# Routed expert products with the weights held and the tokens streamed, weight slices copied to fixed slots, and routing rows normalized by GpSimd

## The edit

- The two up products of a tile swap operands: each 128x128 block of the weight is stationary and the tile's 128 token columns move, so that the result is already transposed. The four transposes back (`pe_gT`) and their copy (`copyT`) are gone; GELU and the product write `gl` in the form that `pe_down` takes as stationary.
- The expert's w1 slice is copied by ScalarE and its w2 slice by VectorE to two fixed slots each (in `ymask` and `ctx_in`). Both engines now read the expert's number at run time.
- GpSimd writes the normalized routing rows, chunk by chunk, during the second attention, where VectorE wrote all of them after it. TensorE transposes the first two chunks among the last steps of the attention.
- The scatters wait for the positions (`pos`) alone, not for the tile table as well, and `update(0)` of the shared expert stands behind the routing.

```diff
@@ -281,8 +281,9 @@
         rowx_token = rowx_words.bitcast(U32).rearrange("p (b w) -> p b w", w=RW)[:, :, P:RW]
         xs = sb("xs", [P, 2, P])
         gl = tws
-        gT = ymask[:].rearrange("p u b d -> p u (b d)")
         yo = sb("yo", [P, 2, P])
+        w1_now = ymask[:].rearrange("p u b d -> p u (b d)")
+        w2_now = ctx_in[:].rearrange("p u b d -> p u (b d)")
         ygath = tbuf[:].rearrange("p k (b d) -> p (k b) d", d=P)
         rows_dram = dram("rows_dram", [NX, P, RW])
         y_dram = dram("y_dram", [(B + NX) * P, P])
...
         s_rl = [item("s_rl_even", 16), item("s_rl_odd", 16)]
-        s_xtp, s_xs, s_h, s_gl, s_g, s_gtp, s_gt, s_o, s_yo = (
-            item(f"s_moe_{k}") for k in ("xtp", "xs", "h", "gl", "g", "gtp", "gt", "o", "yo"))
+        s_w1n, s_w2n = item("s_moe_w1_copied"), item("s_moe_w2_copied")
+        s_xtp, s_xs, s_h, s_h2, s_gl, s_g, s_o, s_yo = (
+            item(f"s_moe_{k}") for k in ("xtp", "xs", "h", "h2", "gl", "g", "o", "yo"))
...
                 elif l == 1:
                     pool_rstd_chunk(pool, n, c)
+                    moe_rows_pool(pool, c)
                 else:
...
                 dve.tensor_tensor(xc, xc, bank[3][:], ALU.add).then_inc(s_su, 1)
-            for c in range(NC):
-                rstd_ready(dve, norm(st), c)
-                for b in range(c * CB, (c + 1) * CB):
-                    ins = dve.tensor_scalar(rowx[:, b, 0:P], x_sb[:, b, :], mv[:, b, 0:1], rstd[:, b:b + 1],
-                                            ALU.subtract, ALU.mult)
-                ins.then_inc(s_xn, 1)
...
             mul(4)
-            update(0)
             s = tiles
...
             ch.step(dve.tensor_reduce(rs[:, 5, :], a, AX.X, ALU.add))
-            dve.tensor_copy(pos[:], rs[:, 5, :])
+            dve.tensor_copy(pos[:], rs[:, 5, :]).then_inc(s_dve1, 1)
 
             x3 = rx[:].rearrange("p (j e) -> p j e", e=NE)
             ch.step(dve.tensor_tensor(x3, C["tile_no"].unsqueeze(2).broadcast_to([P, NX, NE]), over(e1, NX), ALU.is_ge))
             tj = rt[:, 7].rearrange("p b e -> p (b e)")[:, 0:NX]
             ch.step(dve.tensor_reduce(tj, x3, AX.X, ALU.add))
             dve.tensor_scalar(etab[:], tj, float(NE - 1), None, ALU.min).then_inc(s_dve1, 1)
+            update(0)
             for g in range(6, NC * FK):
                 mul(g)
-                if g % FK == 0:
+                if g > FK and g % FK == 0:
                     update(g // FK - 1)
             update(NC - 1)
 
+        def moe_columns_pe(pe, c):
+            t = tjob(ST_MOE, c)
+            pe.wait_ge(s_xn, past(t - NC))
+            pe.wait_ge(s_xT, past(t - 2))
+            for k in range(CB):
+                mm = pe.transpose(bank[c % 2][:, k * P:(k + 1) * P], rowx[:, c * CB + k, 0:P], ident)
+            mm.then_inc(s_tr, 1)
+
+        def moe_first_columns_pe(pe):
+            for c in range(2):
+                moe_columns_pe(pe, c)
+
         def moe_shared_pe(pe):
             st = ST_MOE
...
-                mm.then_inc(s_tr, 1)
 
             def logits(c):
                 pe.wait_ge(s_xT, past(tjob(st, c)))
@@ -1708,17 +1710,17 @@
                 c, f = g // FK, g % FK
                 pe.wait_ge(s_sg, past(g - 2))
                 pe.wait_ge(s_sm, past(g - 2))
+                if g < 2:
+                    pe.wait_ge(s_xup, past(upd(ST_ATT[1], B - 2 + g)))
                 xc = xcols[:, c * CW:(c + 1) * CW]
                 pe.matmul(bank[4 + g % 2][:], wmoe[:, NE, f * P:(f + 1) * P], xc, start=True, stop=True)
                 pe.matmul(bank[6 + g % 2][:], wmoe[:, NE, FF + f * P:FF + (f + 1) * P], xc, start=True, stop=True).then_inc(s_sh, 1)
-            columns(0)
-            columns(1)
             logits(0)
             up(0)
-            columns(2)
+            moe_columns_pe(pe, 2)
             logits(1)
             up(1)
...
 
-        def pe_up(pe, n, e):
+        def pe_up(pe, n):
             u = n % 2
             pe.wait_ge(s_xs, past(n))
             pe.wait_ge(s_gl, past(n - 2))
             pe.wait_ge(s_g, past(n - 2))
-            pe.matmul(bank[u][:], xs[:, u, :], wslice(e, 0, FF), start=True, stop=True)
-            pe.matmul(bank[2 + u][:], xs[:, u, :], wslice(e, FF, FF), start=True, stop=True).then_inc(s_h, 1)
-
-        def pe_gT(pe, n):
-            u = n % 2
+            for ps, w, ready, done in ((bank[u], w1_now, s_w1n, s_h), (bank[2 + u], w2_now, s_w2n, s_h2)):
+                pe.wait_ge(ready, past(n))
+                for f in range(FK):
+                    mm = pe.matmul(ps[:, f * P:(f + 1) * P], w[:, u, f * P:(f + 1) * P], xs[:, u, :], start=True, stop=True)
+                mm.then_inc(done, 1)
+
+        def pe_down(pe, n, e):
             pe.wait_ge(s_g, past(n))
-            pe.wait_ge(s_gt, past(n - 2))
-            for f in range(FK):
-                mm = pe.transpose(bank[4 + u][:, f * P:(f + 1) * P], gl[:, u, f * P:(f + 1) * P], ident)
-            mm.then_inc(s_gtp, 1)
-
-        def pe_down(pe, n, e):
-            pe.wait_ge(s_gt, past(n))
             pe.wait_ge(s_yo, past(n - 1))
             for f in range(FK):
-                mm = pe.matmul(bank[7][:, 0:P], gT[:, n % 2, f * P:(f + 1) * P], wslice(e, 2 * FF + f * P, P),
+                mm = pe.matmul(bank[7][:, 0:P], gl[:, n % 2, f * P:(f + 1) * P], wslice(e, 2 * FF + f * P, P),
                                start=(f == 0), stop=(f == FK - 1))
...
             moe_shared_down_pe(pe, NC - 1)
-            pe_up(pe, 0, e[0])
+            pe_up(pe, 0)
             pe.wait_ge(s_su, past(NC - 1))
-            for j in range(NX + 1):
+            for j in range(NX):
                 if j + 1 < NX:
-                    pe_up(pe, j + 1, e[j + 1])
+                    pe_up(pe, j + 1)
                 if j + 2 < NX:
                     pe_tileT(pe, j + 2)
-                if j > 0:
-                    pe_down(pe, j - 1, e.pop(j - 1))
+                pe_down(pe, j, e.pop(j))
                 if j + 2 < NX:
                     e[j + 2] = expert(pe, j + 2)
-                if j < NX:
-                    pe_gT(pe, j)
 
         def act_tile(act, n):
...
             act.wait_ge(s_h, past(n))
-            act.wait_ge(s_gtp, past(n - 2))
+            act.wait_ge(s_o, past(n - 2))
...
                 gelu(g)
+            act.wait_ge(s_dve1, DVE1["route"])
+            act.wait_ge(s_w5e, 16 * len(loads5e))
+            e = {n: expert(act, n) for n in range(2)}
+            for n in range(2):
+                act_weights(act, n, e.pop(n))
             act_tile(act, 0)
             act_tile(act, 1)
+            e[2] = expert(act, 2)
             act_gelu(act, 0)
             for j in range(NX - 1):
+                if j + 2 < NX:
+                    act_weights(act, j + 2, e.pop(j + 2))
                 act_gelu(act, j + 1)
                 if j + 2 < NX:
                     act_tile(act, j + 2)
+                if j + 3 < NX:
+                    e[j + 3] = expert(act, j + 3)
+
+        def act_weights(act, n, e):
+            act.wait_ge(s_h, past(n - 2))
+            act.activation(w1_now[:, n % 2, :], wslice(e, 0, FF), ACT.Copy).then_inc(s_w1n, 1)
+
+        def dve_weights(dve, n, e):
+            dve.wait_ge(s_h2, past(n - 2))
+            dve.tensor_copy(w2_now[:, n % 2, :], wslice(e, FF, FF)).then_inc(s_w2n, 1)
 
         def moe_dve(dve):
             def mul(n):
                 dve.wait_ge(s_gl, past(n))
+                dve.wait_ge(s_h2, past(n))
                 dve.tensor_tensor(gl[:, n % 2, :], gl[:, n % 2, :], bank[2 + n % 2][:], ALU.mult).then_inc(s_g, 1)
-
-            def copyT(n):
-                dve.wait_ge(s_gtp, past(n))
-                dve.wait_ge(s_o, past(n - 2))
-                dve.tensor_copy(gT[:, n % 2, :], bank[4 + n % 2][:]).then_inc(s_gt, 1)
 
             def down(n):
 
@@ -1850,15 +1858,21 @@
                 if n >= 2:
                     dve.wait_ge(s_placed[n % 2], 16 * (n // 2))
                 dve.tensor_copy(yo[:, n % 2, :], bank[7][:, 0:P]).then_inc(s_yo, 1)
+            dve.wait_ge(s_dve1, DVE1["route"])
+            dve.wait_ge(s_w5e, 16 * len(loads5e))
+            e = {n: expert(dve, n) for n in range(2)}
+            for n in range(2):
+                dve_weights(dve, n, e.pop(n))
+            e[2] = expert(dve, 2)
             mul(0)
-            mul(1)
-            copyT(0)
             for j in range(NX):
                 if j + 2 < NX:
-                    mul(j + 2)
+                    dve_weights(dve, j + 2, e.pop(j + 2))
+                if j + 1 < NX:
+                    mul(j + 1)
+                if j + 3 < NX:
+                    e[j + 3] = expert(dve, j + 3)
                 down(j)
-                if j + 1 < NX:
-                    copyT(j + 1)
 
         def moe_update(dve, ch, c):
...
 
+        def moe_rows_pool(pool, c):
+
+            pool.wait_ge(s_st, past(2 * (2 * (B + CB - 1) + 1) + 1))
+            for b in range(c * CB, (c + 1) * CB):
```

(23 more changed lines are left out.)

## The computation

```python
def _L2_ffn_ref(x, w1s, w2s, w3s, W1, W2, W3, Wg):      # HIDDEN 128, INTER 512, 8 experts
    def geglu(x, w1, w2, w3):
        return jax.nn.gelu(x @ w1, approximate=False) * (x @ w2) @ w3
    xf = x.reshape(-1, C)                                # x is layernorm(x)
    shared = geglu(xf, w1s, w2s, w3s)
    idx = jnp.argmax(xf @ Wg, axis=-1)
    final = jnp.zeros_like(xf)
    for e in range(N_EXPERTS):
        y = geglu(xf, W1[e], W2[e], W3[e])
        final = final + jnp.where((idx == e)[:, None], y, 0.0)
    return (shared + final).reshape(B, T, C)
```

## Where the time went without the edit

| | before |
|---|---|
| median of 3 runs | 686.38 us (683.61 to 686.43) |
| the profiled execution, its span | 680.67 us, 678.7 us |
| PE busy, PE weight loads busy | 554.8 us (82%), 341.4 us (50%) |
| DVE, ACT, POOL busy | 432.6 us (64%), 329.0 us (48%), 137.6 us (20%) |
| from the last attention update (369.22 us) to the first scatter (403.23 us) | 34.0 us |
| 16 scatters (L1904), one | 969 ns busy, 1.26 us apart |
| shared expert's last group ends, first tile's transpose starts | 424.3 us, 427.46 us |
| expert loop, first product to last output evicted | 433.6 to 509.8 us |
| GELU of a tile (L1809, ACT, 128x512), evicted rows (L1804, ACT, 128x128) | 597 ns, 273 ns |
| product of a tile (L1840, DVE), transposed copy (L1845, DVE), output (L1852, DVE) | 689, 690, 285 ns |
| attention bias add on GpSimd (L2121, 128x512 f32) | 1279 ns |

### Profiler output for the unedited kernel

The page is one execution under the profiler, slowest core; times in us unless marked ns, Lnnn a source line. Parts: engine busy times, 40 slices in busy tenths (PEclk is TensorE's granted clock), DMA queues, the critical chain, the costliest instruction groups (busy, mean ns, idle before and its releaser), DMA issues.

```text
span 678.7 us, 14223 instructions
## 1 busy us (share of the span) xinstructions
PE 554.8 (82%) x5262; PEld 341.4 (50%) x5262; DVE 432.6 (64%) x1173; ACT 329.0 (48%) x567; POOL 137.6 (20%) x187
## 2 busy tenths in 40 slices
PE   4876999887897995659997999799982689995686
PEld 3753555575662222236664655566761256663133
DVE  5755899757573658558886263254445578996775
ACT  3663776635434551437774222122210367774787
POOL 3455111111010001600001017023232302221110
PEclk9996999959766998759999699899995779996556
DMA  6399820003399000479103801341107573000001
GB/s 174 80 285 308 171 56 2 3 0 100 100 221 214 1 0 0 109 145 163 57 28 114 286 9 55 67 86 44 44 28 162 113 138 58 29 2 1 0 16 47
DMA packets 46195, 59.71 MB, mean 88 GB/s; under 512 B 9041, under 2 KB 37073, under 8 KB 43825
## 3 DMA queue, kind: packets, MB, share of 16 engines
q1 hardware_dynamic: 42000, 48.03, 29.7%
q0 software_dynamic: 3168, 10.38, 6.0%
q10 hardware_dynamic: 960, 0.40, 0.2%
HBM read 38.91 MB, written 19.88 MB: 87 GB/s over the span
## 4 chain that ended last, share of the span: by engine, by line
PE 51%; DVE 23%; issue 12%; ACT 6%; DMA 4%; POOL 2%; SPq 1%; POOLq 0%; DVEq 0%; ACTq 0%
DVE negm L719 6%; PE chain_ps L693 6%; PE score_ps L655 4%; PE prob_ps L675 3%; PE chain_ps L1776 3%; PE score_ps L1761 3%; PE prob_ps L1762 3%; PE chain_ps L714 3%; PE prob_ps L1497 2%; PE prob_ps L680 2%; PE prob_ps L467 2%; POOL rows_dram L1904 2%; PE chain_ps L709 2%; PE prob_ps L665 2%; DVE xn L1043 2%
## 5 line engine op out<-in xcount | busy, mean ns | idle before, releaser
L719 DVE TENSOR_REDUCE negm<-score_ps 128x8 f32<-128x1024 f32 x96 | 117.4, 1223 | 31.2 <-PE score_ps L655 29.6
L807 ACT ACTIVATE probs<-prob_ps 128x1024 f32<-128x1024 f32 x96 | 95.0, 1023 | 3.4 <-PE prob_ps L680 2.4
L1022 POOL TENSOR_TENSOR rstd<-vareps,neg_half 128x4 f32<-128x4 f32 x24 | 24.9, 1035 | 228.2 <-DVE vareps L776 228.2
L693 PE MATMUL chain_ps<-probs,v_in 128*18 128x128 f32 x1536 | 63.2, 281 | 2.0 <-issue 1.4
L801 ACT ACTIVATE maxrows<-prob_ps 128x512 bf16<-128x512 bf16 x48 | 28.7, 597 | 41.7 <-PE prob_ps L665 41.7
L693 PEld LDWEIGHTS chain_ps<-probs,v_in 128*18 128x18 f32 x1536 | 34.6, 99 | 16.6 <-issue 8.9
L1809 ACT ACTIVATE tws<-score_ps 128x512 f32<-128x512 f32 x23 | 13.7, 597 | 58.1 <-PE prob_ps L1762 58.1
L1840 DVE TENSOR_TENSOR tws<-tws,prob_ps 128x512 f32<-128x512 f32 x23 | 15.8, 689 | 37.4 <-ACT tws L1809 37.4
L675 PE MATMUL prob_ps<-maxrows,selb 48*128 48x512 bf16 x192 | 38.8, 401 | 0.0
L1909 POOL DMA_INDIRECT y_dram<-yo,xr x23 | 22.0, 957 | 65.7 <-DVE yo L1852 65.7
L795 ACT ACTIVATE attT<-chain_ps 128x128 f32<-128x128 f32 x48 | 13.3, 277 | 44.1 <-PE chain_ps L709 44.1
(11 more groups left out here) (352 smaller groups left out, 1309.4 us busy)
## 6 DMA issues: line engine op xcount, KB each, us to landing
qk_parts<-parts SPq DMA_DIRECT2D x48, 192.0 KB, 5.1
wmoe<-qk_parts SPq DMA_DIRECT2D x48, 128.0 KB, 5.4
wmoe<-in_L_ffn_W SPq DMA_DIRECT2D x24, 256.0 KB, 6.1
v_rows<-wmoe SPq DMA_DIRECT2D x12, 432.0 KB, 5.6
v_in<-v_rows SPq DMA_DIRECT2D x12, 432.0 KB, 3.3
wmoe<-qk_parts POOLq DMA_DIRECT2D x24, 128.0 KB, 7.2
k_own<-qk_parts SPq DMA_DIRECT2D x24, 128.0 KB, 4.8
k_own<-qk_parts POOLq DMA_DIRECT2D x12, 128.0 KB, 5.9
```

Of the source, the lines that this page charges most:

```text
L693: mm = pe.matmul(chain_of(n)[OW * j:OW * j + 18, pair * P:(pair + 1) * P], w, probs[:, pair, half * 512 + j * P:half * 512 + (j + 1) * P], ...
L719: dve.tensor_reduce(negm[:, n % 2, pair, :], score_ps[:].rearrange("p f (h k) -> p (f h) k", h=GH), AX.X, ALU.max, negate=True).then_inc(s ...
L807: act.activation(probs[:, pair, :], prob_ps[pair][:].rearrange("p f n -> p (f n)"), ACT.Exp, scale=float(1 / np.sqrt(HD))).then_inc(s_exp, 1)
L1022: pool.tensor_tensor(rstd[:, cs], vareps[:, cs], neg_half[:, 0:CB], ALU.pow).then_inc(s_rstd, 1)
```

## On the chip

The kernel now needs 2.7% less time.

| | before | after |
|---|---|---|
| median of 4 runs | 686.40 us | 673.30 us (663.53 to 681.18) |
| time, after to before | | 0.9728, interval 0.9668 to 0.9789 |
| the profiled execution, its span | 680.67, 678.7 us | 663.53, 661.6 us |
| PE busy | 554.8 us | 534.7 us |
| PE weight loads busy | 341.4 us | 348.1 us |

The ratio leaves out two disturbed runs of the changed kernel and rests on its other two (663.53 and 671.40 us), so it lies lower than the ratio of the medians of all four (0.981).

What follows compares the result with a forecast made beforehand. The prediction took TensorE to bound the expert loop; 8 (loop) + 3.5 (loop's end) + 5 (start) = 16.5 us saved, less 1.5 for GpSimd disturbing VectorE, gave 671 us, range 663 to 681.

Steps and rivals of the forecast that it cites:

- A tile costs 2.78 us: Expert loop on TensorE: with the transposes back gone, a tile needs 1.78 + 0.11 + 0.89 = 2.78 us, 0.38 less.
- ScalarE and VectorE stay hidden: Expert loop: the weight copies, GELU and evictions on both engines total 1.5 to 1.6 us a tile, under TensorE's 2.78.
- The strongest way to the slower side: Expert loop: expert-number reads over 2 us a tile make it near 4 us, ending at about 695 us; chance of slower 0.07.
- Loop 8 us and tail 3.5 us: Expert loop: about 8 us less over 22 tiles; after its last up product some 2.7 us instead of 6.2, 3.5 less.
- Start 5 us: After the second attention: logits start at once, about 4 us less, and scatters not awaiting the tile table, 1 more.
- The scatters bring the first tile forward: Between routing and expert loop: the scatters, and with them the first tile, move up as much as the start's gain.
- 1.5 us for GpSimd beside the attention: Second attention: 1.5 us taken off the gain because GpSimd's rows disturb VectorE there.

## Review

### Why the prediction held, and which of its terms were mis-sized

The kernel became faster, to 0.9728 of its time (0.9668 to 0.9789), a median of 673.3 us where 671 was forecast. The main cause is in two halves that were each run alone: the expert loop with weights stationary and no transposes back took the kernel to 0.9872 (8.8 us less), and the routing rows written during the attention took it to 0.9890 (7.9 us less). Of the second half, 3.4 to 5.7 us in the traces are TensorE's clock, and 3.2 us are the earlier start.

**A tile costs 2.78 us: right.** The prediction priced the new up products by the down product, which already had their shape (128 moving columns, 0.11 us an instruction), and dropped 0.44 us of transposes. The trace shows 2.79 us a tile, against 3.16. The sixteen smaller products cost hardly more than the four long ones (1.79 us against 1.72), and the gain is the 0.44 us of transposes less that 0.07.

**ScalarE and VectorE stay hidden: right.** VectorE's copy of a 128x512 slice was even cheaper than taken, 0.42 us instead of 0.6; the page "VectorE: DVE Perf Modes" of the Trainium skill (What auto-detection actually checks) says that the engine takes a double-rate mode for an operation with one source when source and destination are in SBUF and their outermost dimensions are both even or equal. The 0.42 us, beside 0.69 us for the 128x512 eviction from PSUM in the kernel before, agree with that. The strongest way to the slower side, a register read of over 2 us a tile, did not come: with each read made twice the turn stayed at 2.79 us, and ScalarE showed 0.4 us for one read.

**Loop 8 us and tail 3.5 us: the mechanism right, the sum too large.** From the first up product to the last output the loop lost 7.7 us (76.2 to 68.5), not 11.5. The tail alone gave 3.3 (6.24 to 2.98). Its new length was put at 2.7 us, though the terms named for it (two down products, a GELU and a product) add up to 3.07; 2.98 with the last eviction was measured, as the first down product runs beside the GELU and the product. The rest of the loop gave 4.5, where 8 was taken. One part of the difference is counted twice: the tail of the kernel before held three down products and the new one holds two, but the third, 0.9 us, is now within the loop and is not saved. Some 3 us more went to two waits that the prediction left out. The first w2 copy stood behind an update and register reads on VectorE, and TensorE waited 1.4 us for it. A tile's rows came 0.8 us late: their load stood behind six loads of keys on the same queue and took 5.78 us to land instead of 1.9. The products behind both waits were somewhat slower. The first wait is shown by removal: with VectorE's copies put ahead of the update and TensorE's reads ahead of its wait it was gone, and the loop took 66.7 us. That the key loads cause the second is argued from the order of the queue and not shown; no run moved them.

**Start 5 us: the step that failed.** The prediction counted 4 us for logits that start at once and 1 us for scatters that start sooner. From the last update of the attention to the first tile's transpose the trace gave 8.9 us (58.2 to 49.3). What was missed is TensorE's clock. In the kernel before, TensorE stood idle for 2.46 us while VectorE normalized rows; during that time its granted clock fell to 0.50 of full speed and stayed there for 13.6 us, nearly all of it dense work. The shared expert's products took 2.06 us there and 1.10 later. The prediction had a slow duration in its rows (1.76 us for eight logit products) and did not ask why it was slow.

Nothing of the routing has to move to win that back: with 28 useless transposes in and before the gap, the kernel before became faster (ratio 0.9925, 0.9878 to 0.9972; about 5 us by the ratio, 2.6 us by the medians of all runs), and the clock stayed at 1.00. How much the clock is worth depends on the trace it is compared with. With the transposes added, the stretch from the attention's last update to the shared expert's last product took 50.7 us. The same code without them took 56.4 us in the kernel before, with the clock low for 13.6 us, and 54.1 us in the run that changed only the loop, with the clock low for 10.3 us: so 5.7 or 3.4 us. The kernel after took 47.6 us, 3.2 less than the filled one with both at full clock. These 3.2 us are the earlier start, where the prediction had 5. The two chunks of transposes within the attention are 1.1 us of it: put back behind the attention, they lengthened the stretch to the first tile from 49.3 to 50.4.

The change does not always keep the clock up. Of five traces with rows by GpSimd, three show 1.00 through this stretch; in the other two, the kernel after with only its later reads of the expert's number changed, it was at 0.50 for 3.4 us, and the stretch to the last product took 49.2 us instead of 47.6. What decides between them is open.

**The scatters bring the first tile forward: needed, but not what sets it.** They did start 10.8 us sooner behind the last update (34.0 to 23.2), but the first tile's transpose moved by 8.9 only. In both kernels it starts 1.8 us after the shared expert's last product. These 1.8 us are TensorE's reads of the expert's numbers behind that wait: with them placed ahead of it, 0.06 us was left. TensorE's own work sets this stretch, which is why the clock counted in full. The scatters had little room, though: in the kernel before, the first tile's rows landed only 0.97 us before its transpose, so by that slack most of the 8.9 us would have been lost had they not moved too. With the 28 transposes alone they already started 5.7 us sooner (28.3 us behind the last update), with the logits that they depend on at full clock.

**1.5 us for GpSimd beside the attention: not seen.** GpSimd's rows took 0.78 us each, but a batch of the attention takes 4.14 us before and after. First the kernel before, then the kernel after:

```profile
334.44 0.29 DVE L760 TENSOR_TENSOR x_sb<-x_sb,chain_ps 128x128 f32<-128x128 f32 x1
...
338.58 0.29 DVE L760 TENSOR_TENSOR x_sb<-x_sb,chain_ps 128x128 f32<-128x128 f32 x1
```

```profile
348.32 0.29 DVE L762 TENSOR_TENSOR x_sb<-x_sb,chain_ps 128x128 f32<-128x128 f32 x1
...
352.46 0.29 DVE L762 TENSOR_TENSOR x_sb<-x_sb,chain_ps 128x128 f32<-128x128 f32 x1
```

The attention as a whole did take longer in the trace of the kernel after, 68.5 us from its first update to its last against 60.6, behind a load of values that took 7.2 us. That is not GpSimd's work: the run with the new loop and the old routing shows the same (67.3 us), and the run with the rows by GpSimd and the old loop does not (60.0 us).

The forecast of the sum came out near partly by luck, because two errors offset each other: the start gave 4 us more than said, through a clock that the prediction did not mention, and the loop 4 us less.

### What to carry to other kernels

Before pricing a move by its idle time, look at the granted clock behind that idle time: an idle stretch of 2.5 us on TensorE went with a further 3.4 to 5.7 us lost to slow products here, and useless transposes in and before it won them back. A float32 product with a 128x128 weight block stationary and 128 columns moving costs nearly the same per column as one with 512 moving (0.89 against 0.86 us for 512 columns), so choose the operand roles by the layout that the next step needs and drop the transposes. Where a loop reads an index at run time, place the first reads and first copies ahead of the last wait before the loop.

### What the runs showed of the hardware

- With 28 float32 transposes of the identity, eight in the attention's last step and twenty behind it, TensorE's clock stayed at 1.00 where it fell to 0.50 without them in both traces of that code. The page "TensorE: Matmul & The Clock Gate" of the Trainium skill (Part 4: PE-mode transpose) says that transposes do not count as TensorE activity in the way that matmuls do; in the one trace of this kernel the full clock held through a stretch in which TensorE did little else, and the measurement decides.
- An equal idle time does not always bring the clock down. Before the first tile TensorE is idle about 3.1 us in the kernels before and after; the shared expert's 32 products that follow took 3.79 us in the kernel after and 5.42 in the kernel before, where the clock was at 0.50 for 3.4 us.
- The clock also fell where no idle stretch stood. In two runs of the changed kernel the clock fell to 0.50 for 3.4 us behind the attention, after work whose gaps were under 0.4 us each.
- GpSimd needs 0.78 us for a 128x128 float32 `tensor_scalar` with two scalars per partition (4 in 3.12 us), VectorE 0.26 (16 in 4.18 us).
- Earlier work can be lost without any change to it. The profiled execution of the kernel after reached the first batch's update of the second attention 6.7 us sooner (301.95 against 308.66 us), with higher granted clocks between 100 and 200 us (0.91 against 0.85) in code that the change doesn't touch. A load of values that took 7.2 us then stood in its chain, and it ended that attention 1.2 us later. So these 6.7 us are no part of the change's gain.
